# Three batches of expert outputs added back through two buffers instead of three, with the sums spread over the last six slots

## The diff under test

The three buffers for x1 (the tiles w_early, negmax and o_sb) and the three for the expert outputs become two of each, in probs_mem; batch b uses number b % 2. The reads of batches 0 and 1 are issued ahead of the load of slot 36 instead of behind that of slot 38. Batch 2 is read only when the result of batch 0 has been written to HBM. Of the sums, one stands behind each of the slots 33 to 38 and six after them. The first x1 loads no longer wait for the cross step and for s_elo.

```diff
-        SUMS_BEHIND = {SLOTS - 2: 3, SLOTS - 1: 3}
+        AT_SUMS = OLD_END + 2                      # OLD_END = 31, SLOTS = 39, RB = 4
-            back = carve(probs_mem, 0, [P, B - 1, 2, TT, C], F32)
+            back = carve(probs_mem, 0, [P, 2, 2, TT, C], F32)
+            x1_in = carve(probs_mem, 4096, [P, 2, TT, C], F32)
-            x1_in = [w_early[:]..., negmax[:]..., o_sb[:]...]
@@ SyncE
                 sp.wait_ge(s_pv, B * 32)
-                sp.wait_ge(s_elo, 2 * NE)
-                sp.wait_ge(s_step, step_done("cross"))
                 sp.wait_ge(s_x1out, 16 * (B - 1))
-                for b in range(B - 1):
-                    load_x1(b)
-                for s in range(RB, SLOTS):
-                    load_slot(s)
-
-                for k in range(OLD_END - RB, OLD_END):
-                    sp.wait_ge(*stored(k))
-                for b in range(B - 1):
-                    outputs_back(b)
+                load_x1(0)
+                load_x1(1)
+                for s in range(SLOTS):
+                    if s == OLD_END + 1:
+                        for k in range(OLD_END - RB, OLD_END):
+                            sp.wait_ge(*stored(k))
+                        outputs_back(0)
+                        outputs_back(1)
+                    if s + RB < SLOTS:
+                        load_slot(s + RB)
                 result(0)
+                sp.wait_ge(s_out, 16)
+                load_x1(2)
+                outputs_back(2)
+                result(1)
                 for s in range(SLOTS - RB, SLOTS):
                     sp.wait_ge(*stored(s))
                 ...                                # back_late, as before
-                for b in range(1, B - 1):
-                    result(b)
+                result(2)
@@ VectorE, in the loop over slots
-                    for i in range(SUMS_BEHIND.get(s, 0)):
-                        sums(sum(SUMS_BEHIND.get(k, 0) for k in range(s)) + i)
-                for i in range(sum(SUMS_BEHIND.values()), OLD):
+                    if s >= AT_SUMS:
+                        sums(s - AT_SUMS)
+                for i in range(SLOTS - AT_SUMS, OLD):
                     sums(i)
```

More of the change, by code:

```diff
@@ L424, in flamingo_layer @@
             tbp = sb("tbp", [P, C], F32)
-            x1_in = [w_early[:].rearrange("p (t c) -> p t c", c=C),
-                     negmax[:].rearrange("p a t n -> p (a t n)").rearrange("p (t c) -> p t c", c=C),
-                     o_sb[:].rearrange("p a n -> p (a n)").rearrange("p (t c) -> p t c", c=C)]
             w_slot = carve(qk, 0, [P, RB, 2, 2, W_COLS], F16)
@@ L631, in outputs_back @@
                         at = choice * TILES * P + b * T
-                        sp.dma_start(back[:, b, choice], ys_dram[at:at + T].rearrange("(t p) c -> p t c", p=P)
+                        sp.dma_start(back[:, b % 2, choice], ys_dram[at:at + T].rearrange("(t p) c -> p t c", p=P)
                                      ).then_inc(s_back[b], 16)
                 def load_x1(b):
-                    sp.dma_start(x1_in[b], x1_rows[b]).then_inc(s_x1in[b], 16)
+                    sp.dma_start(x1_in[:, b % 2], x1_rows[b]).then_inc(s_x1in[b], 16)
                 def result(b):
                     sp.wait_ge(s_acc, TT * (b + 1))
-                    sp.dma_start(out_rows[b].rearrange("t p c -> p t c"), x1_in[b]).then_inc(s_out, 16)
+                    sp.dma_start(out_rows[b].rearrange("t p c -> p t c"), x1_in[:, b % 2]).then_inc(s_out, 16)
                 for s in range(RB):
@@ L1379, in sums @@
                     dve.wait_ge(s_x1in[b], 16)
-                    weighted_sum(x1_in[b][:, t, :], back[:, b, 0, t, :], i, 0).then_inc(s_link, 1)
+                    weighted_sum(x1_in[:, b % 2, t, :], back[:, b % 2, 0, t, :], i, 0).then_inc(s_link, 1)
                     dve.wait_ge(s_link, at + 1 + i + 1)
-                    weighted_sum(x1_in[b][:, t, :], back[:, b, 1, t, :], i, 1).then_inc(s_acc, 1)
+                    weighted_sum(x1_in[:, b % 2, t, :], back[:, b % 2, 1, t, :], i, 1).then_inc(s_acc, 1)
                 for s in range(SLOTS):
```

## What the kernel has to compute

```python
x = x + jnp.tanh(g_xattn[0]) * attention(layernorm(x), ctx_512, ...)      # called x1 below
logits = layernorm(x).reshape(2048, 256) @ router_w.T                     # 8 experts
topk_vals, topk_idx = jax.lax.top_k(logits, 2)
weights = jax.nn.softmax(topk_vals, axis=-1)
h = gelu(einsum('td,edf->etf', tokens, w1));  out_all = einsum('etf,efd->etd', h, w2)
output = sum(weights * out_all[chosen two experts], axis=1)
return x + jnp.tanh(g_ffn[0]) * output
```

## Where the time went without the edit

| | before |
|---|---|
| time, median of 3 runs | 625.42 us (624.12 to 629.75) |
| profiled execution, its own time | 624.12 us |
| its span | 622.3 us |
| PE / DVE / ACT / POOL busy | 559.7 / 505.7 / 368.7 / 212.5 us |
| DMA, mean rate over the span | 139 GB/s |
| chain that ended last | PE 58%, DVE 27%, issue 6%, POOL 5%, ACT 3%, DMA 1% |

### Its profile

The page is one execution under the profiler, slowest core; times in us unless marked ns, Lnnn a source line. Parts: engine busy times, 40 slices in busy tenths (PEclk is TensorE's granted clock), DMA queues, the critical chain, the costliest instruction groups (busy, mean ns, idle before and its releaser), DMA issues.

```text
span 622.3 us, 13857 instructions
## 1 busy us (share of the span) xinstructions
PE 559.7 (90%) x5236; PEld 292.2 (47%) x5236; DVE 505.7 (81%) x1159; ACT 368.7 (59%) x540; POOL 212.5 (34%) x281
## 2 busy tenths in 40 slices
PE   3999979999999899999999999999888987999990
PEld 2555333333333433343433333433323977899980
DVE  4676777899899899999798998687934788777777
ACT  4545513765566567658566667668568564566661
POOL 5200002132222341651142553243562266743331
PEclk9999977999999999999999999999999999999996
DMA  6879888199983141232141241221023323333386
GB/s 158 281 236 356 308 256 207 35 256 278 269 224 103 35 136 43 92 130 68 64 152 35 77 144 52 68 76 62 18 71 118 104 69 103 104 96 95 87 270 221
DMA packets 71761, 86.47 MB, mean 139 GB/s; under 512 B 8368, under 2 KB 63280, under 8 KB 71696
## 3 DMA queue, kind: packets, MB, share of 16 engines
q1 hardware_dynamic: 68288, 76.27, 41.2%
q0 software_dynamic: 3408, 9.33, 4.4%
HBM read 43.03 MB, written 42.55 MB: 138 GB/s over the span
## 4 chain that ended last, share of the span: by engine, by line
PE 58%; DVE 27%; issue 6%; POOL 5%; ACT 3%; DMA 1%; DVEq 0%; SPq 0%; POOLq 0%; ACTq 0%
PE bank L1636 11%; DVE negmax L1024 11%; PE bank L1722 6%; PE bank L1732 5%; PE bank L1532 5%; PE bank L1511 4%; PE bank L1679 4%; PE bank L1537 4%; PE bank L1682 4%; PE bank L1545 3%; PE bank L1518 3%; PE bank L1593 2%; POOL xs_dram L785 2%; PE bank L1557 2%; ACT probs_mem L883 2%
## 5 line engine op out<-in xcount | busy, mean ns | idle before, releaser
L883 ACT ACTIVATE probs_mem<-bank 128x1024 f32<-128x1024 f32 (+3 forms) x256 | 211.3, 864 | 147.4 <-PE bank L1682 145.7
L1024 DVE TENSOR_REDUCE negmax<-bank 128x1 f32<-128x512 f32 x256 | 159.3, 681 | 3.9 <-PE bank L1537 3.4
L1636 PE MATMUL bank<-probs_mem,v_all 128*32 128x512 f32 (+3 forms) x1024 | 116.0, 525 | 3.5 <-POOL probs_mem L742 2.2
L1679 PE MATMUL bank<-qk 64*128 64x512 f16 (+3 forms) x512 | 116.7, 343 | 1.0 <-ACT probs_mem L883 0.7
L1682 PE MATMUL bank<-maxrow,pick 64*128 64x512 f16 (+3 forms) x512 | 114.8, 338 | 0.0
L1537 PE MATMUL bank<-qk 64*128 64x512 f16 x256 | 89.3, 389 | 11.2 <-DVE negmax L1024 8.9
L741 POOL TENSOR_TENSOR pool_tick<-half_neg 128x1 f32<-128x1 f32 x64 | 12.5, 196 | 186.4 <-ACT probs_mem L883 185.7
L796 POOL DMA_INDIRECT ys_dram<-v_all,target x39 | 45.0, 1153 | 67.4 <-DVE target L1349 43.4
L1732 PE MATMUL bank<-qk,v_all 128*128 128x256 f16 x468 | 57.8, 274 | 9.0 <-DVE v_all L1354 9.0
L1537 PEld LDWEIGHTS bank<-qk 64*128 64x128 f16 x256 | 22.8, 93 | 86.4 <-DVE negmax L1024 61.7
L1722 PE MATMUL bank<-v_all,qk 128*128 128x128 f16 x936 | 59.8, 221 | 1.3 <-ACT v_all L910 1.3
(11 more groups left out here) (217 smaller groups left out, 797.5 us busy)
## 6 DMA issues: line engine op xcount, KB each, us to landing
xs_dram<-xn SPq DMA_DIRECT2D x16, 1028.0 KB, 16.5
k_dram<-arena SPq DMA_DIRECT2D x32, 256.0 KB, 3.1
qk<-q_dram SPq DMA_DIRECT2D x16, 512.0 KB, 4.2
qk<-k_dram SPq DMA_DIRECT2D x16, 512.0 KB, 5.0
w_early<-in_L_ffn_w_dram SPq DMA_DIRECT2D x16, 512.0 KB, 3.8
v_all<-xs_dram SPq DMA_DIRECT2D x39, 128.5 KB
q_dram<-arena SPq DMA_DIRECT2D x16, 256.0 KB, 3.3
probs_mem<-ys_dram SPq DMA_DIRECT2D x6, 512.0 KB, 6.8
```

The lines of the kernel that those rows point to most:

```text
L883: act.activation(probs[:, u % 4, 2 * pair:2 * pair + 2, 0:n], bank[:, 2 * pair:2 * pair + 2, 0:n], ACT.Exp).then_inc(s_exp, 1)
L1024: ins = dve.tensor_reduce(negmax[:, par, q, c:c + 1], bk_, X, ALU.max, negate=True)
L1636: last = pe.matmul(bank[32 * j:32 * j + 32, SUM_BANK, q0:T], v_all[:, b if g >= 0 else b - 1, half, kt, h:h + 32], probs[:, kt, j, 0:T - q ...
L1679: pe.matmul(bank[:, j, 0:T - q0], k_st[rows_of(j), g, half, piece, kt * P:(kt + 1) * P], q_st[rows_of(j), g, half, piece, q0:T], start=Tru ...
```

## A guess before measuring

TensorE was taken to pace the slots before the change, VectorE the end and, after the change, the slots too. The slot path's +5 us and the buffer path's +6 us, taken side by side, gave 630.8 us, range 626.0 to 635.5.

## Measured

The edit cost 1.5% of the run time.

| | before | after |
|---|---|---|
| time, median | 625.98 us (624.12 to 629.75, 4 runs) | 636.23 us (633.73 to 638.43, 4 runs) |
| ratio to before | | 1.0152, 95% interval 1.0119 to 1.0185 |
| profiled execution, its own time / its span | 624.12 / 622.3 us | 636.56 / 634.8 us |
| PE / DVE busy | 559.7 / 505.7 us | 562.7 / 505.9 us |
| mean granted TensorE clock | 0.978 | 0.966 |

The kernel became slower, by 1.5%. The two profiled executions lie 12.5 us apart in their spans, the medians 10.25 us. The profiled run of before is its fastest, so the traces overstate the loss a little; what follows splits the traces.

What follows compares the result with a forecast made beforehand.

Steps and rivals of the forecast that it cites:

- Slot 36's load: Slots 36 to 38: load issued about 593.5 us behind four reads, landing near 597.5, while TensorE wants it at about 594.
- VectorE as the one who sets the slots: From slot 33: first sum waits for batch 0's outputs, VectorE loses some 4 to 5 us, slots stay VectorE-bound.
- +5 us for the slots: Slots into tail: last scatter and batch 3's reads move from 612.3 to about 617 us, the end by as much.
- The two buffers: Tail: batch 2 read after result 0 lands near 612 us; sums start near 618, batch 3's near 622.5, +6 us.
- the two paths: Late slots, +5 us at the end, and batch 2 read only after result 0 has landed, +6 us; called similar.
- the slot path: From slot 33 to the end: VectorE's late first sum delays the slots, last scatter and last sums, +5 us.
- the buffer path: Tail: batch 2's reads wait for result 0, delaying its four sums and then batch 3's, +6 us.
- Moving the sums away from the last slots: Slot 38: three sums no longer hold it up, giving back at most 1.9 us.
- The earlier x1 loads: Near 477 us: first x1 loads issued earlier, worth nothing measurable.
- The strongest way to no slowdown: Slots: reads land in 3 us, none starves, sums hide in idle time, slot 38 ends 1.8 us earlier; 623.5 us.

## Afterwards

### Why the prediction was right in its direction and short in its size

The forecast was 630.8 us, 5.4 us above the 625.42 us that it started from, within 626.0 to 635.5. It gave 0.54 to a change within 1% and only 0.42 to slower by over 1%. The medians say 636.23 against 625.98 us, slower by 1.5%. The ratio 1.0152 times 625.42 is 634.9, in the upper end of the range, while the median itself lies just above it.

**The main cause.** The change puts 2 MB of reads ahead of the load of slot 36's 128 rows in SyncE's program order. The load goes out at 593.36 us and lands 7.5 us later; TensorE, which sets the pace of the slots and was busy without a gap, waits 5.72 us. With this one move made in the kernel before, its three buffers and its sums behind slots 37 and 38 kept, it took 633.38 us against 626.48, ratio 1.0115. With 1 MB moved it took 627.88, and with SyncE's wait moved but no bytes 626.08. So bytes in the queue, not the wait of the issuing engine, carry two thirds to three quarters of the loss (6.9 of 10.25 us by the medians, 1.15 of 1.52% by the ratios).

In the changed kernel's record of DMA packets, 1,977 of the 2,048 packets of the four reads have started when the slot load's first one does, at 597.90 us. The Trainium skill, in DMA: Bandwidth & Descriptors, section Queues, rings and completion order, says that on each DMA engine descriptors are consumed in ring order. The traces agree: the same load took 4.2 us behind 1 MB and 7.5 us behind 2 MB.

**Slot 36's load: the time of issue right, the landing mis-sized.** The prediction had it issued at 593.5 us (593.36 measured). Its working came out there with some luck: it allowed 0.81 us for each of the four reads, 3.2 in all, where they took 2.03 and another 1.1 passed until the load was out. It had the load landing near 597.5, in 4 us, 3.5 us after TensorE wants it. It took 7.5, and TensorE waited 5.7. The reads themselves took longer: 2.1 MB of them and a scatter of 0.13 MB moved at 344, 378 and 356 GB/s from 592 to 598 us. Then the last sixteenth of the slot loads' packets came up to 1.4 us behind the others; the likely reason, inferred and not shown, is one packet of 16,384 bytes that loads instructions and took 1.16 us from 597.92. In a kernel with the same 2 MB ahead, the spread sums and only batch 2's x1 read late, that packet fell elsewhere; the load took 6.22 us and TensorE waited 4.44.

**The lower clock was left out.** TensorE had been busy without a gap at a granted clock of 1.00. After 5.7 us of idleness its next slot took 5.1 us instead of 2.87: 2.2 us more. In the changed kernel the granted clock was:

```profile
596.00:600.00 4.00, 0.00 (x0) 0.00 (x0) 3.55 (x9) 0.00 (x0) 1.85 (x1) 0.80 1.05 345
602.00:604.00 2.00, 2.00 (x21) 2.00 (x19) 0.00 (x0) 0.14 (x1) 0.00 (x0) 0.50 0.00 0
606.00:608.00 2.00, 2.00 (x35) 1.94 (x33) 1.73 (x5) 1.26 (x3) 0.81 (x1) 1.00 0.00 0
```

The column before the last two is the clock: 0.50 is 1.2 GHz, 1.00 is 2.4 GHz. With 1 MB ahead of the load TensorE idled 1.07 us and the clock stayed at 1.00.

**VectorE as the one who sets the slots: wrong.** The prediction had VectorE lose 4 to 5 us at its first sum and bind every slot after it, as a sum takes 0.95 us and only 0.6 us a slot are free. It waited 2.11 us, inside TensorE's wait, and afterwards waited itself 3.82 us for ScalarE. Spreading the sums cost nothing and won nothing that can be measured: with the reads of batches 0 and 1 moved ahead and three buffers kept, it was 632.85 us with spread sums and 633.38 us without, both at ratio 1.0115. VectorE does bind, for 7.44 us, where the changed kernel's reads are put back behind the slot loads with the sums left spread: 639.08 us. The prediction's reading of that coupling was sound for another kernel than the one it judged. Its +5 us for the slots lies near the 4.7 us that the early reads cost without the clock's part (6.9 less 2.2), but it was reached by a path that did not bind: luck.

**The two buffers: right mechanism, some 5 us too early.** The prediction had result 0 land near 612 us, batch 2's sums start near 618, and batch 3's near 622.5, +6 in all. The sums started at 623.13 and 627.68: result 0 went out at 610.65, the reads that wait for it at 615.39, and these took over 7 us to land. The prediction also missed that this traffic delays slot 38's scatter, behind which the reads of batch 3 wait: 6.28 us to land instead of 2.41 in the same kernel with three buffers. The two effects overlap. VectorE is busy with batch 2 until 626.9 us, however the scatter fares, and the late reads of batch 3 add one wait, for its second half:

```profile
630.42 1.80 DVE L1354 SCALAR_TENSOR_TENSOR xa<-probs_mem,v_all,xa 128x256 f32<-128x256 f32 x4 [0.95 <-DMA probs_mem<-ys_dram]
```

So a scatter in 2.41 us would have saved 0.95 us here, by estimate, and the late sums alone carry most of the tail's loss.

The same page and section of the Trainium skill says that a DMA's semaphore increment lands only after every earlier write from that DMA engine, across its queues. The scatter comes from GpSimd's queue and the reads from SyncE's, but in this trace that rule is not what makes the scatter late: its own packets move only from 622.2 to 623.5 us, and it lands 0.4 us behind the last of them, as with three buffers (619.0 to 619.6, landing 0.35 behind). Why its packets wait that long beside the reads stays open.

With only batch 2's x1 late (0.5 MB) and its outputs in a third buffer, the kernel took 633.25 us and the scatter 3.68. From TensorE's last matmul to the end it is 14.8 us with three buffers, 16.1 with the late x1, and 18.3 with the late outputs as well. The late megabyte of outputs is the larger part of the cost, and the late x1 about 1.3 us of it. The whole cost of the two buffers is 3.4 us between medians (636.23 against 632.85), 2.3 by the ratios, and 3.6 between the spans of those two kernels (634.8 against 631.2); the earlier x1 loads are in this difference too.

**Adding the two paths.** The step that failed most is how the terms were put together. The prediction gave +5 us to the slot path and +6 to the buffer path, and its forecast of +5.4 lets them run side by side, with the end set by one of them. The second begins where the first has already cost its time: result 0 waits for the sum behind slot 36, which the stall pushes back, and batch 2's reads wait for result 0. By medians and traces the loss is 4.7 us for the slots, 2.2 for the clock and 3.4 for the buffers, 10.3 in all, where 10.25 was measured. The clock and the buffers, 5.6 us, are what lies between 630.8 and 636.2.

**What held.** Moving the sums away from the last slots was foreseen to give back at most 1.9 us at slot 38 and gives 1.0: TensorE's wait for VectorE there falls from 1.58 to 0.59 us. The earlier x1 loads were foreseen to be worth nothing measurable: the slots stand 0.9 us later in the changed kernel, and were 0.8 later in the kernel before with only the reads moved, whose x1 loads wait as before. The strongest way to no slowdown, reads landing in 3 us and slot 38 ending 1.8 us earlier, did not occur: the first pair of reads was there after 5.3 us.

### What to carry to other kernels

Before moving a large transfer ahead of a small one that the pacing engine needs, price the small one as if it landed after all bytes issued ahead of it in its queue, with a margin for what moves beside it, and compare with the moment at which it is wanted; moving the issuing engine's wait alone is free as long as that slack lasts. A long stall of the pacing engine costs more than its length when its clock falls behind it. Sharing a buffer that has to be written out before it is filled again moves its refill into the tail, where it also delays the last small transfers. A cost that starts from the end of another is added to it.

### What the runs showed of the hardware

- A load of 128.5 KB landed 4.2 us after issue behind 1 MB in the same queue and 6.2 to 7.5 us behind 2 MB; with nothing ahead it was there within 3.9 us. Behind 2 MB its first packet started when 1,977 of the 2,048 packets ahead had started, at 597.90 us.
- One packet of 16,384 bytes that loads instructions took 1.16 us. In three of four traces with 2 MB ahead it fell into the slot loads' stretch, and a sixteenth of their packets came up to 1.4 us behind the others; in the fourth it fell elsewhere, and none did.
- A scatter of one slot from GpSimd's queue landed in 2.4 us with SyncE's queue nearly quiet, in 3.7 us with 0.5 MB of late x1 loaded by SyncE, and in 6.3 us with 1.5 MB of late reads, where its packets moved only in the last 1.7 us before it landed.
- TensorE's clock stayed at 1.00 over an idle time of 1.07 us, and stood at 0.50 behind one of 5.72 us, where the next slot's matmuls took 5.1 us instead of 2.87; it was back at 1.00 in the window from 606 to 608 us, where work had begun again at 600.90.
